# Causal attention layers: the chunk of queries as the outer loop, the other work as items between its steps, and the sums of a step as one 512-column group

**Profile.** How to read it: one execution, slowest core, us unless ns; L and a number is a source line. 1 busy time by engine, 2 the same in 40 slices (tenths; PEclk the granted TensorE clock), 3 DMA queues, 4 the chain that set the end, 5 groups by cost and what they waited for, 6 DMA issues and landing times.

```text
span 1104.1 us, 23428 instructions
## 1 busy us (share of the span) xinstructions
PE 965.3 (87%) x9312; PEld 388.1 (35%) x9312; DVE 788.6 (71%) x1082; ACT 709.4 (64%) x1368; POOL 155.0 (14%) x319
## 2 busy tenths in 40 slices
PE   6488898989889899896788998898898988999996
PEld 3122333333233334473222332333333344445544
DVE  7999898988989873347988889898898933301302
ACT  2145788888888887744346888788888877412210
POOL 2211002112111221222110121112002211000000
PEclk9658999999999999998569999999999999999998
DMA  5641101011010000007201010100100000000000
GB/s 198 221 164 49 31 21 34 16 31 38 4 43 24 16 2 3 1 1 234 75 1 30 17 38 16 31 24 16 34 25 26 3 2 1 1 1 1 19 1 20
DMA packets 38045, 41.70 MB, mean 38 GB/s; under 512 B 4272, under 2 KB 36272, under 8 KB 37808
## 3 DMA queue, kind: packets, MB, share of 16 engines
q1 hardware_dynamic: 36080, 32.79, 9.5%
q10 hardware_dynamic: 1856, 7.42, 1.8%
HBM read 26.16 MB, written 13.63 MB: 36 GB/s over the span
## 4 chain that ended last, share of the span: by engine, by line
PE 59%; DVE 29%; ACT 6%; issue 4%; DMA 1%; POOL 0%; POOLq 0%; SPq 0%; DVEq 0%; ACTq 0%
DVE maxp L1049 23%; PE OT L667 17%; PE MX L611 10%; PE ST L838 10%; PE ST L645 9%; ACT work L904 4%; PE MX L617 2%; PE MX L775 2%; PE MX L724 2%; PE ST L789 1%; ACT O L885 1%; PE ST L827 1%; PE ST L627 1%; PE ST L570 1%; PE MX L743 1%
## 5 line engine op out<-in xcount | busy, mean ns | idle before, releaser
L904 ACT ACTIVATE work<-ST 128x512 f32<-128x512 f32 (+1 forms) x1152 | 596.4, 574 | 171.3 <-PE ST L645 158.9
L1049 DVE TENSOR_REDUCE maxp<-MX 128x2 f32<-128x1024 f32 (+2 forms) x576 | 636.5, 1161 | 66.1 <-PE MX L617 46.2
L667 PE MATMUL OT<-work,Vq 128*32 128x256 f32 (+1 forms) x4608 | 360.8, 390 | 14.1 <-ACT O L885 12.9
L611 PE MATMUL MX<-Kn,Qn 48*128 48x512 bf16 (+3 forms) x768 | 145.9, 383 | 42.2 <-DVE maxp L1049 31.9
L667 PEld LDWEIGHTS OT<-work,Vq 128*32 128x32 f32 x4608 | 97.7, 110 | 167.3 <-issue 130.4
L645 PE MATMUL ST<-Qn,Kn 51*128 51x512 bf16 (+3 forms) x768 | 131.3, 359 | 4.6 <-ACT work L904 2.1
L611 PE MATMUL MX<-Kr,Qr 48*128 48x512 bf16 (+3 forms) x512 | 95.3, 375 | 19.7 <-DVE maxp L1049 18.5
L838 PE MATMUL ST<-work,W 128*128 128x512 f32 x256 | 110.2, 592 | 0.0
L611 PEld LDWEIGHTS MX<-Kn,Qn 48*128 48x128 bf16 x768 | 38.7, 96 | 171.9 <-DVE maxp L1049 100.8
L645 PE MATMUL ST<-Qr,Kr 51*128 51x512 bf16 (+3 forms) x512 | 90.5, 360 | 6.5 <-ACT work L904 2.0
L479 POOL TENSOR_TENSOR waited<-mhalf 128x4 f32<-128x4 f32 x96 | 19.0, 198 | 497.1 <-ACT work L904 497.1
(11 more groups left out here) (107 smaller groups left out, 657.3 us busy)
## 6 DMA issues: line engine op xcount, KB each, us to landing
Kr<-k_all SPq DMA_DIRECT2D x64, 96.0 KB, 2.3
Qn<-q_all SPq DMA_DIRECT2D x48, 96.0 KB, 2.3
Kn<-k_all SPq DMA_DIRECT2D x48, 96.0 KB, 2.4
W<-pack ACTq DMA_DIRECT2D x1, 3658.0 KB, 14.5
q_all<-O SPq DMA_DIRECT2D x8, 384.0 KB, 2.8
k_all<-O SPq DMA_DIRECT2D x8, 384.0 KB, 3.3
q_all<-O SPq DMA_DIRECT2D x8, 256.0 KB, 3.1
k_all<-O SPq DMA_DIRECT2D x8, 256.0 KB, 3.3
```

Of the source, the lines that this page charges most:

```text
L611: mm = pe.matmul(dst[h], Q[rows, a0 + x, at + i * P:at + (i + 1) * P], K[rows, a0 + x, k * CH:k * CH + width], start=True, stop=k < c)
L667: mm = pe.matmul(OT[32 * j:32 * j + 32, n0:n1], Vq[:, tile, j, :], probs[:, u % SLOTS, j, col + n0 - t0:col + n1 - t0], start=(tile == 0 a ...
L904: act.activation(probs[:, u % SLOTS, j, 0:WIDTH[u]], ST[:, n % RING, 0:WIDTH[u]], ACT.Exp).then_inc(s_exp, 1)
L1049: dve.reduce_max(maxp[:, c % 2, 4 * i:4 * i + 4, k].rearrange("p (a h) -> p h a", h=2) [:, :, a0:a0 + heads], MX[:, 2 * (n % 2):2 * (n % 2 ...
```

**Timings so far.**

| | us | share of the span |
|---|---|---|
| profiled execution, its own time | 1105.85 | |
| its span | 1104.1 | |
| TensorE (PE) busy | 965.3 | 87% |
| VectorE (DVE) busy | 788.6 | 71% |
| ScalarE (ACT) busy | 709.4 | 64% |
| GpSimd (POOL) busy | 155.0 | 14% |
| maxima on VectorE, line 1049, 576 of them | 636.5 | |
| exponentials on ScalarE, line 904, 1152 of them | 596.4 | |

**Computes.**

```python
def attention(x, Wq, Wk, Wv, Wo, causal, H=16, HD=8):      # T=2048, D=128, float32
    q, k, v = split(x @ Wq), split(x @ Wk), split(x @ Wv)   # layer 0: + biases, rope on q and k, 4 K/V groups
    scores = q @ k.T / sqrt(HD); scores = where(causal, scores, -inf)
    return softmax(scores) @ v  ->  @ Wo + bo

x = layernorm(x + attention_0(x))
x = layernorm(x + gelu(x @ w1 + b1) @ w2 + b2)                       # 512 hidden
x = layernorm(x + attention_1(x))
h = silu((x @ A.T) * sa) * ((x @ B.T) * sb)                          # 512 hidden
h = gelu((h @ H1.T) * s1);  h = gelu((h @ H2.T) * s2)                # 512 x 512 each
x = layernorm(x + (h @ W3.T) * s3)
```

**Modification.** The nesting becomes layer, chunk, quad: 32 phases and 288 steps in one sequence over both layers. Everything else but the lead (the projections of chunks 0 and 1 of layer 0) and the last MLP is cut into items, and a step may carry one between its two halves: projections of chunks 2 and 3, then for every chunk the turning of the sums, the output product, the layer norm, the MLP of layer 0 and the projections of layer 1. An item's product uses the third bank of ST, which the scores leave free at such steps. The sums of a step are one group of 512 columns for each head, of 9 rows in place of 32, at the end of the step. The queries and the keys of a phase are loaded once, the keys kept for all quads; the normalising of the layer norms and the negated maxima go to GpSimd, which runs that work in order with the masking of the diagonal blocks. The first MLP's Gelu is one instruction for 2048 columns. The core of the diff (lines taken away are left out; the functions before are shown above):

```diff
+LEAD = 3
+LAG = 2
+SLOTS = 4
+QR = 6
+PHASES = [(L, c, g) for L in range(2) for c in range(NC) for g in range(QUADS)]
...
+STEPS = [(f, tiles) for f, (_, c, _) in enumerate(PHASES) for tiles in steps_of(c)]
+NS = len(STEPS)
+START = [min(t for t in range(NS) if STEPS[t][0] == f) for f in range(NF)] + [NS]
...
+ROWS_AT = {START[f] - 2: f for f in range(1, NF)}
+def lay(chain, first, taken):
+    steps, at = [], first
+    for kind, L, c, i, gap in chain:
+        at += gap
+        while at in taken or at in ROWS_AT:
+            at += 1
+        taken.add(at)
+        steps.append((at, (kind, L, c, i)))
+        at += 1
+    return steps
+def project_chain(c):
+    return [(kind, 0, c, 0, 0) for kind in ("q", "qs", "k", "ks", "v")]
...
+def output_chain(L, c):
+    return [("turn", L, c, i, 0) for i in range(TPC)] + [("tattn", L, c, 0, 0), ("wo", L, c, 0, 0), ("chan", L, c, 0, 2)]
+def mlp_chain(c):
+    return [("w1", 0, c, m, 0) for m in range(KH)] + [("w2", 0, c, i, 0 if i else 3) for i in range(TPC)] + \
+        [("chan", 0, c, 1, 2)] + [(kind, 1, c, 0, 0) for kind in ("q", "k", "v")]
+def background():
+    taken, items = set(), []
+    for c in (2, 3):
+        items += lay(project_chain(c), 2, taken)
+    for c in range(NC):
+        items += lay(output_chain(0, c) + mlp_chain(c), max(START[phase(0, c, 3) + 1] + LAG + 1, items[-1][0] + 1), taken)
+    for c in range(NC - 1):
+        items += lay(output_chain(1, c), max(START[phase(1, c, 3) + 1] + LAG + 1, items[-1][0] + 1), taken)
+    return items
+ITEMS = background()
+ITEM = dict(ITEMS)
+AT = {what: t for t, what in ITEMS}
...
+def max_path():
+    due = [(2 * (START[f] - LEAD), MAX_END[f]) for f in range(2, NF)]
+    may = [(2 * (LOAD_AT[f] + 2) if f >= QR else 0, MAX_END[f]) for f in range(NF)]
+    level, path = float(MAX_END[1]), []
+    for h in range(2 * NS + 1):
+        path.append(int(level + 1e-6))
+        ahead = [(n - level) / (at - h) for at, n in due if at > h]
+        level += max(ahead) if ahead else 0.0
+        level = min(level, max(n for at, n in may if at <= h + 1))
+    return path
+PATH = max_path()
...
+def bank_plan():
+    last = [None, None, None]
+    order = [0, 1, 2]
+    use, bank, held = {}, {}, {}
+    avoid = {}
+    for t, _ in ITEMS:
+        for h in (2 * t, 2 * t + 1, 2 * t + 2):
+            avoid[h] = True
+    for t, (kind, L, c, i) in ITEMS:
+        if kind == "w2" and i:
+            for h in range(2 * (AT["w2", L, c, i - 1]), 2 * t):
+                avoid[h] = True
+    def take(what, clear):
+        b = [x for x in order if x != 2 or not clear][0]
+        order.remove(b)
+        order.append(b)
+        use[what] = len(use)
+        bank[what] = b
+        held[what] = last[b]
+        last[b] = ("use", use[what])
+    take(("rows", 0), False)
+    for t in range(NS):
+        for a in range(2):
+            for j in (2 * a, 2 * a + 1):
+                take((t, j), avoid.get(2 * t + a, False))
+            if a == 0 and t in ROWS_AT:
+                take(("rows", ROWS_AT[t]), avoid.get(2 * t + 1, False))
+            if a == 0 and t in ITEM:
+                what = ITEM[t]
+                if what[0] != "w2" or what[3] == 0:
+                    held[what] = last[2]
+                    last[2] = ("tenancy", TENANT[what])
+                    order.remove(2)
+                    order.append(2)
+    return use, bank, held
...
+        def spare(what):
+            if what in LAST_CHAIN:
+                return OT[:, :] if LAST_CHAIN.index(what) % 2 else MX[:, 3, :]
+            return ST[:, 2, :]
...
+            store_first(0)
+            for f in range(QUADS):
+                load(f)
...
+            store_first(1)
+            for f in range(QUADS, QR):
+                load(f)
...
+            place_max(0)
+            for t in range(NS):
+                if t in ROWS_AT:
+                    place_max(ROWS_AT[t])
+                if t in STORE_AT:
+                    store_first(STORE_AT[t])
+                for f in range(QR, NF):
+                    if LOAD_AT[f] == t:
+                        load(f)
...
+            def normalise(kind, L, c):
+                ln = LN[kind, L, c]
+                powers(ln)
+                pool.wait_ge(s_rs, ln + 1)
+                for i in range(TPC):
+                    ins = pool.tensor_scalar(X[:, TPC * c + i, :], Y[:, ln % 2, i, :], mean_var[:, ln % 2, i, 0:1],
+                                             rstd[:, ln % 2, i:i + 1], ALU.subtract, ALU.mult)
+                ins.then_inc(s_ln, 1)
...
+            def scores(t, a):
+                f, tiles = STEPS[t]
+                g = PHASES[f][2]
+                if t == START[f] and a == 0:
+                    pe.wait_ge(s_mq[f % QR], 64 * (f // QR + 1))
+                let_go((t, 2 * a))
+                let_go((t, 2 * a + 1))
                 for tile, t0, col in tiles:
                     for h in range(2):
                         rows = slice(ROWS * h, ROWS * h + MROW + 3)
+                        mm = pe.matmul(ST[:, BANK[t, 2 * a + h], col:col + CH - t0], KK[rows, a, g, tile * P:(tile + 1) * P],
+                                       Q[rows, f % QR, a, t0:CH], start=True, stop=True)
                         if tile == tiles[-1][0]:
                             mm.then_inc(s_st, 1)
...
+            def sums(t, part):
+                f, tiles = STEPS[t]
+                L, c, g = PHASES[f]
+                if part != 1:
+                    if t == START[f]:
+                        if f:
+                            pe.wait_ge(s_oe, f)
+                        else:
+                            pe.wait_ge(s_vones, 2)
+                        if L or c >= 2:
+                            pe.wait_ge(s_bgr, TENANT["v", L, c, 0] + 1)
+                    if t in DIAG:
+                        pe.wait_ge(s_tri, DIAG.index(t) + 1)
                     else:
+                        pe.wait_ge(s_exp, USE[t, 3] + 1)
+                low, high = (0, CH) if part is None else (part * CH // 2, (part + 1) * CH // 2)
                 for tile, t0, col in tiles:
+                    n0 = max(t0, low)
                     for j in range(4):
+                        if n0 < high:
+                            mm = pe.matmul(OT[32 * j:32 * j + HD + 1, n0:high], V[L][:, tile, 4 * g + j, :],
+                                           probs[:, t % SLOTS, j, col + n0 - t0:col + high - t0],
+                                           start=(tile == 0 and low == 0), stop=(t + 1 == START[f + 1] and tile == tiles[-1][0]),
                                            skip_group_check=True)
+                if part != 0:
                     mm.then_inc(s_pv, 1)
...
+            def item(what):
+                kind, L, c, i = what
+                bank = spare(what)
+                if kind != "w2" or i == 0:
+                    if what in HELD:
+                        let_go(what)
+                    if TENANT[what]:
+                        pe.wait_ge(s_bgr, TENANT[what])
+                xt = XT[:, c * CH:(c + 1) * CH]
+                if kind in ("q", "qs", "k", "ks"):
+                    if L:
+                        pe.wait_ge(s_scaled, 2)
+                    else:
+                        pe.wait_ge(s_xin2, 16)
+                    mm = pe.matmul(bank, w("W" + kind + ("1" if L else "")), xt, start=True, stop=True)
+                elif kind == "v":
+                    for t in range(TPC):
+                        mm = pe.matmul(bank[:, t * P:(t + 1) * P], xt[:, t * P:(t + 1) * P], w("Wv1" if L else "Wv"),
+                                       start=True, stop=True)
+                elif kind == "turn":
+                    pe.wait_ge(s_oe, phase(L, c, 3) + 1)
+                    for g in range(QUADS):
+                        mm = pe.transpose(bank[:, g * P:(g + 1) * P], O[:, (NC * L + c) % 2, g, i * P:(i + 1) * P], w("ident"))
+                elif kind == "tattn":
+                    for t in range(TPC):
+                        mm = pe.transpose(bank[:, t * P:(t + 1) * P], attn[:, t, :], w("ident"))
+                elif kind == "wo":
                     pe.wait_ge(s_rest, 16)
+                    for t in range(TPC):
+                        mm = pe.matmul(bank[:, t * P:(t + 1) * P], attnT[:, t * P:(t + 1) * P], w("Wo1" if L else "Wo"),
+                                       start=True, stop=True)
+                elif kind == "chan":
+                    pe.wait_ge(s_ln, LN["w2" if i else "wo", L, c] + 1)
+                    for t in range(TPC):
+                        mm = pe.transpose(bank[:, t * P:(t + 1) * P], X[:, TPC * c + t, :], w("ident"))
+                elif kind == "w1":
+                    mm = pe.matmul(bank, w("W1", i, P), xt, start=True, stop=True)
+                else:
+                    pe.wait_ge(s_gelu, c + 1)
+                    for k in range(KH):
+                        mm = pe.matmul(bank[:, i * P:(i + 1) * P], hid0[:, k, i * P:(i + 1) * P], w("W2", k, D),
```

(197 more changed lines are left out.)

1153 lines of the change are left out of this document (424 added, 729 removed).

**After the run.** The edit cost 2.6% of the run time.

The changed kernel takes 1132.12 us, the median of four runs (1124.05 to 1135.88), against 1102.67 us for the kernel before in the same comparison: a ratio of 1.026 (95% interval 1.022 to 1.030), so 2.6% slower. The execution profiled took 1124.05 us, its span is 1122.3 us.

What follows compares the result with a forecast made beforehand. Three engines waiting for one another bound attention at 2.59 us a step; lead 50, attention 746 and last MLP 170 make 966 us, less 25 for fewer sum starts, plus 32 for items: 973 us, range 935 to 1025.

Steps and rivals of the forecast that it cites:

- allowed 32 us: Attention steps: some 107 steps carry an item, adding work and taking the third score bank, at 0.3 us each 32 us.
- a gain of 25 us: Attention sums: of about 56 us of TensorE freed by fewer starts, 25 us credited, VectorE being the next limit.
- the lead would take 50 us: Before attention: the lead projects and stores two chunks instead of four, estimated at 50 us.
- the last MLP 170 us: End of the kernel: the second MLP stands alone and keeps its work, 170 us.
- steps without any other work 746 us: Both attentions: eight head groups at the steady rate, 93.3 us a group and 2.59 us a step, need 746 us.
- together 966 us: Whole kernel: the steady sum of lead, attention and last MLP, 50 + 746 + 170 = 966 us, before two corrections.
- its two corrections: Added to the steady sum of 966 us: 25 us credited for fewer sum starts, 32 us charged for items.
- steady attention: Attention stretch of 280 us: three engines share one rate, 2.59 us a step, none at its limit, TensorE near full.
- the 83 us: The 120 us around first MLP and second projection: 57 exponentials worth 37 us, so about 83 us lost, which the change removes.
- frees about 56 us of TensorE: Attention sums streaming 512 columns: 288 fewer starts at 0.196 us each free about 56 us of TensorE.
- the strongest way to the other side: Attention steps: two score banks and one long sums block make exponentials and scores alternate, 3.1 us a step, 1113 us; slower 0.05.

**Why the prediction was wrong.**

The main cause of the slowdown is the work that was moved between the attention steps. Beside the sums in one block the kernel took 1041.1 us with that work left out and 1132.1 us with it, 91 us more; beside sums in halves, as before the change, it took 962.5 and 1122.3 us, 160 us more. The prediction had allowed 32 us. The moved work holds TensorE for 110 us, and in the steps without it (sums in halves) TensorE had 65 us idle. The other half of the change, the sums as one block, was credited with a gain of 25 us and brought a loss: 79 us with the moved work left out, and some 10 us beside it, where the intervals touch. The two losses overlap, so that together they are 170 us and not 239.

Step by step:

- That the lead would take 50 us, the last MLP 170 us, and steps without any other work 746 us, together 966 us: right. Measured were 47, 170 and 742 us in the kernel without items and with halves, whose time was 962.5 us. So the nesting by chunks does not slow the steps (that kernel leaves the moved work out, so its time is no gain), and the sum was wrong only in its two corrections, the price of the moved work and the credit for the block.
- That an item, one piece of the moved work, costs 0.3 us, so 32 us for 107 of them: this step failed. It put TensorE's time for the items at nothing, though it had itself called TensorE near full in steady attention (303.6 of 340 us busy from 560 to 900 us of the kernel before). The items take 110 us of TensorE, 1.03 us each, 46 us of VectorE and 44 us of ScalarE. In the steps without items (sums in halves) TensorE is busy 677 of 742 us; the 65 us that are idle lie in short gaps, the longest of 1.9 us. The price came out at 160 us, 1.5 us an item, beside halves, and at 91 us, 0.85 us an item, beside the block.
- The error behind it is the 83 us that the prediction called lost in the stage between the attentions, since few exponentials run there. For most of that stage TensorE was not idle. The windows of the kernel before show PE, the first busy time of each row, at 56.3 of the first 60 us here and at 24.6 of the next 40 us, 80.9 of 100 us in all:

```profile
440.00:460.00 20.00, 17.25 (x197) 7.55 (x195) 5.73 (x23) 14.62 (x32) 7.52 (x13) 1.00 0.01 2
460.00:480.00 20.00, 19.28 (x93) 11.44 (x92) 6.95 (x30) 11.87 (x21) 4.25 (x6) 1.00 0.00 1
480.00:500.00 20.00, 19.76 (x131) 15.48 (x130) 11.55 (x42) 8.48 (x14) 3.85 (x6) 1.00 0.17 54
500.00:520.00 20.00, 13.01 (x85) 7.75 (x83) 13.67 (x23) 6.92 (x14) 3.39 (x4) 0.83 0.70 229
520.00:540.00 20.00, 11.59 (x84) 4.35 (x84) 18.47 (x22) 7.00 (x12) 2.88 (x7) 0.63 0.45 143
```

  A check by TensorE's total would have given a warning: 965.3 us before, less some 56 us for the sums, is 909 us, and 973 us would have needed it busy 93% of the time, lead included, against 87%.
- That the block of 512 columns frees about 56 us of TensorE: right in size, 360.8 us of sums became 296.4 us. That 25 us of it would reach the end: wrong in sign, and the second step that failed. In the kernel before with this part alone the time rose from 1101.8 to 1136.1 us, and without items the block costs 79 us (962.5 against 1041.1 us). TensorE's sums take less time in all, but for 1.05 us on end it makes neither scores nor maxima, and the engines that it feeds run dry: in the kernel before ScalarE's waits for scores grew from 158.9 to 195.9 us with the block alone. Two groups of 0.64 us take more of TensorE's time and hold up the others less.
- That the strongest way to the other side is a step of 3.1 us, with two score banks and one long block, giving 1113 us: this is what happened, 3.14 us a step and 1132 us, but it had 5%. Its mechanism is only part of the truth. Two banks in every step do hold every step at 3.28 us (1227.7 us in one run). But with the items' products moved to the banks of the maxima, and three banks for the scores, the time stayed at 1129.6 us, and with no bank lent to the items (what reads their products then reads constants) and the sums in halves the steps with an item still took 3.27 us. A step with an item has several limits near 3.2 us, the exchange of banks, the block, and TensorE's own work; taking away one shows the next. Of the 160 us that the items cost beside halves, the lent bank is 31 us (1122.3 against 1090.8 us). Of the other 128 us, read step by step from the profiled executions, some 83 us lie in the 107 steps with an item, where TensorE is busy 342 of 362 us (256 of 280 us without the items), 17 us in the four steps in which ScalarE runs a Gelu, and the rest in other steps; what it is there was not taken apart.
- Not foreseen, and small: the Gelu between the exponentials. A copy in its place saves 17 us (1115.3 against 1132.1 us). The Trainium skill, "ScalarE: Activation LUTs", section "What ACT_TABLE_LOAD costs", gives 1283 ns for a table load and 1380 ns for a drain with it. The trace agrees with the load, 1.28 us each for two loads a Gelu, and shows no drain of that length beside it: one load starts at 253.32 us, 0.01 us after the exponentials before it end, and the Gelu 0.02 us after the load. TensorE had no bank to fill for 3.5 to 3.9 us at each Gelu, and about when that wait ended its granted clock fell each time to the lower level, 1.2 GHz, for 3 to 14 us. With the copy no wait of over 2 us is left at these places, and the clock fell behind one of the four copies.

What stays open is whether the 10 us between halves and block beside the items are real, since their intervals touch, and what the kernel with items, three banks for scores and no conflict at all would take.

**What to carry to other kernels.**

A stage in which the counted engine rests is not idle time until the other engines' busy times in it have been read: work can be hidden only in the idle time of the engine that does it, so add the moved work to that engine's busy time in the steps that are to take it before crediting anything. Where three engines pass banks round in a ring, look at the longest stretch in which one of them serves nobody, and not only at its busy time: the form that took 58 us off TensorE's sums in the kernel before (360.8 to 303.1 us) made that kernel 34 us slower. Test the two halves of a double change apart and together; here the nesting held 2.58 us a step once the moved work was left out, the moved work alone cost 160 us, the block alone 79 us, and both together 170 us, so that what a part costs depends on what stands beside it.

**What the runs showed of the hardware.**

- Four matmuls of f32 beside each other in column strips, as the sums use them: a group of 512 columns (eight records) takes 1.05 us, one of 256 columns 0.62 to 0.64 us. So the second 256 columns cost about 0.42 us, and by the same rate about 0.2 us of each group do not depend on the columns, an estimate from these two figures.
- A Gelu between exponentials was followed by a lower TensorE clock. ScalarE runs a table load, the Gelu of 2048 columns (1.91 us) and a second load, 4.5 us without an exponential, and TensorE waited 3.9 us of that for a bank. After the second loads that ended at 402 and 598 us the granted clock was at the lower of its two levels, 1.2 GHz, for about 10 us, though TensorE was busy most of that time; a group of sums of 1.05 us took 1.89 us there. Windows of the changed kernel (span, then busy time and count of PE, PEld, DVE, ACT and POOL, PEclk as a share of full speed, DMA share, GB/s):

```profile
385.00:402.00 17.00, 12.75 (x88) 3.37 (x80) 11.07 (x10) 15.25 (x24) 1.86 (x3) 1.00 0.01 2
402.00:413.00 11.00, 9.56 (x42) 2.81 (x42) 4.81 (x4) 6.38 (x12) 0.00 (x0) 0.55 0.15 36
413.00:423.00 10.00, 10.00 (x74) 4.51 (x73) 7.33 (x6) 6.32 (x12) 0.00 (x0) 0.99 0.01 2
```
